# Fused attention and FFN loop: residual sum ahead of k and clip, FFN statistics in tile two, h plus bias ahead of the FFN's scale

## What was changed

On GpSimd the sum `h_b` (h plus the output bias) moves ahead of the three steps of the FFN's scale. On VectorE the FFN statistics move from tile one of the turn after, to tile two of the turn in which the second `h_mid` is written, behind `h_mid` and k; clipping of the hidden layer moves from ahead of `h_mid` to behind k. GpSimd's second sum with the FFN's bias (`f_hb[:, p, 1]`) moves from tile one to tile two. No operation is added or taken away.

```diff
--- before.py
+++ after.py
@@ -1945,6 +1945,11 @@
                             quantize(w1, q1, inv_w1, [KP, KT, HID])
                         if isinstance(n, int) and n == 5:
                             quantize(w2, q2, inv_w2, [128, HJ, D])
+                    if s4:
+                        n, p = s4
+                        pool.wait_ge(res_loaded[p], landed(n, p, B))
+                        reuse(pool, mid_ready, n, 1)
+                        tt(h_b[:], h_res[:, p], b_out[:], ALU.add).then_inc(hb_ready, 1)
                     if i == 0 and d[3]:
 
                         n, p = d[3]
@@ -1953,11 +1958,6 @@
                         f_steps.link(pool, tt(f_r[:, p], f_mv[:, p, :, 1], eps[:], ALU.add))
                         f_steps.link(pool, tt(f_r[:, p], f_r[:, p], power[:], ALU.pow))
                         tt(f_r[:, p], f_r[:, p], inv_a1[:], ALU.mult).then_inc(f_r_ready, 1)
-                    if s4:
-                        n, p = s4
-                        pool.wait_ge(res_loaded[p], landed(n, p, B))
-                        reuse(pool, mid_ready, n, 1)
-                        tt(h_b[:], h_res[:, p], b_out[:], ALU.add).then_inc(hb_ready, 1)
                     if i == 0 and d[4]:
                         pool.wait_ge(clipped, d[4][0] * 2)
                         reuse(pool, down_done, d[4][0])
@@ -1972,7 +1972,7 @@
                         q_steps.begin(pool)
                         q_steps.link(pool, ts(g[:, p], g[:, p], means[:, 3:4], ROUND, ALU.mult, ALU.add))
                         ts(hq[:, p], g[:, p], 1.0, -ROUND, ALU.mult, ALU.add).then_inc(hq_ready, 1)
-                    if i == 0 and d[3]:
+                    if i == 1 and d[3]:
                         n, p = d[3]
                         tt(f_hb[:, p, 1], h_mid[:, p, 1], b2[:], ALU.add).then_inc(f_hb_ready, 1)
                     if i == 1 and d[4]:
@@ -2057,20 +2057,6 @@
                         ts(y[:], h_in[:, p], mv[:, p, 0:1], r[:, p:p + 1], ALU.subtract, ALU.mult).then_inc(y_ready, 1)
                         if isinstance(n, int) and n == 3:
                             prepare_ffn()
-                    if i == 0 and d[3]:
-
-                        n, p = d[3]
-                        f_front.begin(dve)
-                        dve.wait_ge(mid_ready, n * 2)
-                        for c in range(2):
-                            last = nc.vector.bn_stats(f_stats[:, c, :], h_mid[:, p, c, :])
-                        f_front.link(dve, last)
-                        for c in range(2):
-                            last = nc.vector.bn_aggr(f_mv[:, p, c, :], f_stats[:, c, :])
-                        last.then_inc(f_mv_ready, 1)
-                    if i == 0 and d[4]:
-                        clip(*d[4], 0)
-                        clip(*d[4], 1)
                     if i == 1 and d[3]:
 
                         n, p = d[3]
@@ -2095,6 +2081,20 @@
                         for g_ in range(HG):
                             last = ts(k_t[:, p, g_, :], k_p[:, g_ * 128:(g_ + 1) * 128], b_qk[:, 1, g_:g_ + 1], None, ALU.add)
                         last.then_inc(k_ready, 1)
+                    if i == 0 and d[4]:
+                        clip(*d[4], 0)
+                        clip(*d[4], 1)
+                    if i == 1 and d[2]:
+
+                        n, p = d[2]
+                        f_front.begin(dve)
+                        dve.wait_ge(mid_ready, n * 2)
+                        for c in range(2):
+                            last = nc.vector.bn_stats(f_stats[:, c, :], h_mid[:, p, c, :])
+                        f_front.link(dve, last)
+                        for c in range(2):
+                            last = nc.vector.bn_aggr(f_mv[:, p, c, :], f_stats[:, c, :])
+                        last.then_inc(f_mv_ready, 1)
                     if i == 1 and d[4]:
 
                         n, p = d[4]
```

## The computation

```python
# the last two of the tower's parts; h is (64 images, 196 tokens, 192)
h = h + attn(layernorm(h))        # L1 attention
h = h + ffn(layernorm(h))         # L1 FFN, below

def attn(x):                      # sequence axis: 64 images; batch axis: tokens
    q = (x @ Wq.T + bq) * 16 ** -0.5
    k = x @ Wk.T + bk
    v = x @ Wv.T + bv             # 12 heads of 16
    probs = softmax(q @ k.T)      # per token and head, 64 x 64
    return (probs @ v) @ Wout.T + bout

def ffn(x0):
    xq = round(clip(x0 / mean(alpha_a1), -8, 7))
    x1 = xq @ round(clip(w1 / alpha_w1, -8, 7)).T
    x1 = clip(gelu(x1 * alpha_w1 * mean(alpha_a1) + b1), -10, 10)
    hq = round(clip(x1 / mean(alpha_a2), -8, 7))
    x2 = hq @ round(clip(w2 / alpha_w2, -8, 7)).T
    return x2 * alpha_w2 * mean(alpha_a2) + b2
```

## The kernel as it stood

| quantity | value |
|---|---|
| time, median of three runs | 3587.15 us (3581.22 to 3594.56) |
| the profiled execution's own time / its span | 3593.39 us / 3591.6 us |
| first and last `h_mid` of the fused loop | 2417.9 us, 3560.5 us |
| 3000 to 3300 us, busy: PE, VectorE, ScalarE, GpSimd | 266.54, 185.81, 154.11, 121.07 us of 300 |
| 3000 to 3300 us, granted TensorE clock | 0.87 |
| granted clock in one turn, 2900 to 2914 us | 1.00 |
| the same, 2914 to 2916 us / 2916 to 2924 us | 0.53 / 0.50 |
| the same, 2924 to 2926 us / 2926 to 2928 us | 0.91 / 1.00 |

### Its profile

One profiled execution on the slowest core, in us unless ns is written; L12 is line 12 of the kernel. 1 busy time (PEld: TensorE's weight loads), 2 busy tenths in 40 slices (PEclk: granted clock), 3 DMA queues, 4 the chain that ended last, 5 costly groups with the idle time before them and its releaser, 6 DMA issues. The chain is left out here.

```text
span 3591.6 us, 84917 instructions
## 1 busy us (share of the span) xinstructions
PE 3191.9 (89%) x28408; PEld 2714.4 (76%) x28408; DVE 2476.8 (69%) x7158; ACT 1397.3 (39%) x3535; POOL 1745.5 (49%) x3951
## 2 busy tenths in 40 slices
PE   4999999999999999996799999958898889888986
PEld 3788888888888888775566666648888888888885
DVE  4788777887887667765677777746656656565664
ACT  2343334334443344331222222214554555455544
POOL 3555555555555555551455555533334433444344
PEclk9999999999999999997899999978888888888887
DMA  3111111111111111101011111120001000110010
GB/s 85 39 34 36 38 40 39 30 38 40 40 29 39 40 40 34 36 21 29 20 31 33 31 31 33 32 52 24 24 25 26 25 23 25 26 26 23 24 26 18
DMA packets 242042, 117.27 MB, mean 33 GB/s; under 512 B 139380, under 2 KB 240244, under 8 KB 241876
## 3 DMA queue, kind: packets, MB, share of 16 engines
q1 hardware_dynamic: 241972, 116.37, 12.9%
HBM read 80.82 MB, written 29.04 MB: 31 GB/s over the span
## 5 line engine op out<-in xcount | busy, mean ns | idle before, releaser
L475 PE MATMUL bank<-a_xf_t,a_w_gu 96*128 96x256 f32 x1568 | 379.8, 386 | 7.3 <-ACT a_xf_t L758 0.7
L475 PEld LDWEIGHTS bank<-a_xf_t,a_w_gu 96*128 96x128 f32 x1568 | 285.2, 192 | 51.6 <-DVE a_gated L953 18.7
L1276 PE MATMUL bank<-b_w,b_y_t 96*128 96x384 f32 x784 | 289.0, 491 | 1.6 <-ACT b_y_t L1336 1.6
L1317 ACT ACTIVATE b_gelu<-b_z 128x384 f32<-128x384 f32 x196 | 102.4, 523 | 451.5 <-DVE b_z L1443 451.5
L2110 DVE TENSOR_TENSOR c_v<-bank,c_b_v 64x192 f32<-64x192 f32 x196 | 69.7, 356 | 249.4 <-PE bank L1844 247.5
L529 PE MATMUL bank<-a_w_tok,a_pixels 128*128 128x192 f32 x1176 | 205.2, 332 | 34.8 <-DVE keep L939 33.7
L1707 PE MATMUL bank<-c_w_v,c_y_t 96*64 96x96 f32 x1568 | 126.7, 256 | 119.5 <-DVE c_h_mid L2091 119.5
L529 PEld LDWEIGHTS bank<-a_w_tok,a_pixels 128*128 128x128 f32 x1176 | 194.1, 193 | 39.8 <-DVE keep L939 33.7
L999 DVE TENSOR_TENSOR a_scores<-bank,a_mask 128x384 f32<-128x384 f32 x392 | 191.1, 548 | 42.3 <-PE bank L487 41.9
L1307 PE MATMUL bank<-b_w,b_g_t 128*128 128x192 f32 x1176 | 211.1, 330 | 0.7 <-ACT b_g_t L1328 0.7
L1707 PEld LDWEIGHTS bank<-c_w_v,c_y_t 96*64 96x64 f32 x1568 | 107.5, 139 | 135.2 <-DVE c_h_mid L2091 112.0
(11 more groups left out here) (314 smaller groups left out, 8598.8 us busy)
## 6 DMA issues: line engine op xcount, KB each, us to landing
residual<-a_h_new SPq DMA_DIRECT2D x49, 192.0 KB, 2.1
b_h_in<-residual SPq DMA_DIRECT2D x98, 96.0 KB, 1.9
residual<-b_h_new SPq DMA_DIRECT2D x98, 96.0 KB, 1.7
c_h_in<-residual SPq DMA_DIRECT2D x196, 48.0 KB, 2.0
c_h_res<-residual SPq DMA_DIRECT2D x196, 48.0 KB, 2.0
out<-c_h_new SPq DMA_DIRECT2D x196, 48.0 KB, 1.9
a_pixels<-pixels SPq DMA_DIRECT2D x14, 588.0 KB, 4.6
a_at_query<-a_line SPq DMA_DIRECT2D x98, 64.0 KB, 1.9
```

What stands on the lines that cost most here:

```text
L475: last = pe.matmul(gu_p[j % 2][:, part * N2:(part + 1) * N2], w_gu[:, k, part, j * 128:(j + 1) * 128], xf_t[:, k, :], start=(k == 0), stop ...
L1276: last = pe.matmul(up_p[half], y_t[:, p, k, :], w1[:, k, half * HALF:(half + 1) * HALF], start=(k == 0), stop=(k == KT - 1))
L1317: nc.scalar.activation(gelu[:, p, hs], z[:, hs], ACT.Gelu_apprx_tanh).then_inc(gelu_ready, 1)
```

## On the chip

Run time went down by 4.4%.

The changed kernel took 3430.88 us (median; 3426.86 to 3431.9), the kernel before 3590.86 us beside it: ratio 0.9555, 95% interval 0.953 to 0.9579, so about 160 us less.

The account below looks back on a forecast made before the run. The prediction took TensorE, about 89% busy in the fused loop, as the bound, stopped by its wait for h_mid before v. From 3587 us it took 77 for the wait and 70 for the clock: 3440 us, range 3400 to 3512.

Parts of the forecast that it names:

- the clock term: Fused loop: clock falls held 1.6 us a couple, 75 us over 48 couples; 70 us expected back.
- The wait: Tile one, before the v projection: TensorE's 2.4 us wait for h_mid goes, attention ends 1.6 us earlier, 77 us.
- The other side of the prediction: Fused loop: clock falls for another reason in every couple, 91 us more against 77 gained, about 3601 us; slower 0.02.
- both queues: Tile one: h_mid stands on VectorE behind statistics and clip (1.24 us), its addend h_b on GpSimd behind the FFN's scale.
- Moved work: On VectorE: statistics (about 0.85 us) fill a 1.0 us wait; clipping ends near 2911.8, its output used only in tile two.

## Looking back

### Why the prediction was right

The main cause of the 160 us less is that TensorE's wait for `h_mid` ahead of the v projection is gone (82.8 us in 34 turns between 2700 and 3500 us before, no such wait in that stretch after), in two parts of like size: the wait itself, and the clock that it cost. The mechanism came as forecast, in both parts; the size of the clock term was too small, and a second error made up for most of it, so that part of the nearness of 3440 to 3430.9 us is luck.

- **The wait.** The prediction had `h_mid` ahead of TensorE's need, the 2.4 us wait gone, about 0.4 us of idle left for ScalarE's `p_t` copies (the transposed probabilities), and 1.6 us a turn or 77 us in all. With the idle stretch filled by eight matmuls that nobody reads, and the wait as long as before, the kernel's turns at full clock took 21.61 us in the mean; after the change they took 19.94 us. That is 1.67 us, over some 47 turns 79 us. The wait for `p_t` that stayed was 0.16 us and 0.52 us in turn. The idle time ahead of these steps fell by more, by the waits between 2700 and 3300 us from 2.43 us (63.3 us in 26) to 0.35 us (10.1 us in 29); some 0.5 us of that was lost again, because v and probabilities times v, which ran nearly as one behind a late `h_mid` (2.08 us for both in the kernel with only GpSimd's sums moved), now run apart (2.73 us, of which 0.16 us is idle). The prediction's own terms, 2.4 less 0.4, would have given 2.0 us; it does not say how it came to 1.6.
- **The clock.** The prediction had 75 us in the falls, 1.6 us a turn, and 70 us of it to be regained. Both are off, in opposite ways. There was more in the falls: 23.90 - 21.61 = 2.29 us a turn; and with the stretch filled, and no wait removed, the kernel took 3485.8 us, 101 us less. The term was too small because the mean turn was taken as 800 us over 34 waits, 23.5 us, where the starts of the turns give 23.90 us, and because the one turn taken as undisturbed was 21.9 us long. And less of it came back, about three quarters in place of nearly all: 20.50 - 19.94 = 0.56 us a turn stayed lost after the change. So 1.73 us a turn were regained, over 47 turns 81 us. The two terms, 79 and 81 us, make 160 us; the loop itself, with its shorter first and last turns, gave 156 us.
- **What caused the falls.** That was argued from one stretch of the trace; now it is shown that the stretch decides. Extra work in it kept the granted clock at 1.00, against 0.87, and the kernel got faster by doing more. The other side of the prediction, a clock that falls for another reason, did not come. By the Trainium skill, "TensorE: Matmul & The Clock Gate", section "HAM oscillation — how this bites in real kernels", idle gaps in a loop's body drop the clock again and again; this trace agrees, with falls to half speed (1.2 GHz) in 28 of 35 turns, behind a wait for another engine's result.
- **Which part did it.** The prediction named both queues, VectorE's and GpSimd's, as holding `h_mid`, and took the change as a whole. Either half is enough: with the GpSimd half alone (its sum `h_b` early, one later sum in tile two) the kernel took 3407.4 us, with the VectorE half alone (statistics and clip moved) 3427.3 us. With the sum `h_b` early, `h_mid` comes 0.6 to 1.0 us late for TensorE, but the next work behind v waits for p_t anyway, and a turn is as long (19.98 against 19.94 us). With the statistics early, the steps of the scale ahead of `h_b` no longer wait for them. In this sense half of the change was idle: the VectorE moves on top of the GpSimd move gained nothing, and cost 23 us (ratio 0.9555 against 0.9502), by the turns through 10 falls of the clock that the GpSimd half alone did not have while the loop was full.
- **Moved work.** The prediction had the statistics fit into a 1.0 us gap of VectorE in tile two, and the later clip harmless. As to waits both held: after the change TensorE waits for neither, only for `p_t` and `a` (attention's output per head), each 0.5 us at most. But the moves were not harmless to the clock: both kernels that hold them have falls, 10 in the whole change and 14 with the VectorE half alone.

What stays open is why the whole change still has falls where the GpSimd half, with about 0.8 us of idle ahead of v in the mean, has none. Two extra matmuls ahead of probabilities times v took the whole change's falls between 2500 and 3340 us from 10 to none (3420.3 us), so its short idle stretch matters. But its length alone does not decide, since the longer one of the other kernel did no harm. TensorE was not busy less either: 574 of 600 us in the whole change, and 560 us in the kernel without falls. All ten falls begin in, or within half a microsecond behind, the next idle stretch, 0.52 us for `a`; the other kernel has that one too, in every turn. Where in the turn the idle and the small matmuls lie may count; that was not tried.

### What to carry to other kernels

An operand that releases the bottleneck engine can be held by two in-order queues at once: write down when each would let it go, and what the engine behind it waits for next, since past that point an earlier release gave nothing here (19.94 against 19.98 us a turn). Price an idle stretch of TensorE by the stretch and by the slow turns behind it, here 101 us for the clock (3587.1 us to 3485.8 us with the stretch filled) and 78 us for the wait (from there to 3407.4 us with only GpSimd's sums moved, also at full clock). To tell the two apart, fill the stretch with matmuls that nobody reads and see what the clock does.

### What the runs showed of the hardware

GpSimd's tiny steps got longer while VectorE clipped beside them: the same addition of 128x2 took 0.54 us against 0.19 us, and the power 1.02 us against 0.70 us. The Trainium skill, "SBUF — State Buffer", section "Who interferes with whom", says that a VectorE tensor_scalar can take the port pair that it shares with GpSimd for the whole instruction, and that the other then blocks; the 0.35 and 0.32 us more agree with waiting out part of a clip, whose two halves took 1.24 us together.

In the kernel before the clock fell behind an idle stretch of 2.2 to 2.7 us, and not in every turn: 28 of 35 turns lost time, with 23.9, 24.2 or 25.5 us against 21.8 us. An f32 matmul of 96 rows to 128x128 took 0.232 us in a row of 18, and is two records in the trace.

The v projection and probabilities times v took 2.08 us when the second's operand was there before the first had ended, and 2.73 us, with 0.16 us of idle, when the second had to wait for it. Why they gain by running together is not shown.
